# Scan stage: residual added in TensorE's accumulator, closing norm applied by ScalarE

**Profile.** The page is one execution under the profiler, slowest core; times in us unless marked ns, Lnnn a source line. Parts: engine busy times, 40 slices in busy tenths (PEclk is TensorE's granted clock), DMA queues, the critical chain, the costliest instruction groups (busy, mean ns, idle before and its releaser), DMA issues. The chain is left out here.

```text
span 2710.8 us, 49483 instructions
## 1 busy us (share of the span) xinstructions
PE 2163.6 (80%) x19467; PEld 1333.7 (49%) x19467; DVE 1956.2 (72%) x3337; ACT 1395.6 (51%) x2141; POOL 1370.4 (51%) x1035
## 2 busy tenths in 40 slices
PE   4999767776378899999889998999999986875703
PEld 1555545554156566666445554555545443553303
DVE  5775547887566466666478888978889885897577
ACT  1556325554266533333277666566666662431496
POOL 3442345555333000000079889898988987664001
PEclk7999878787588899999899999999999999986857
DMA  5431000000344300000022222222222221000001
GB/s 150 98 89 41 1 5 9 9 8 2 77 107 109 93 5 1 1 1 1 23 66 81 77 72 74 71 78 73 85 72 66 77 71 52 16 9 9 0 0 31
DMA packets 130565, 129.51 MB, mean 48 GB/s; under 512 B 21904, under 2 KB 126112, under 8 KB 127136
## 3 DMA queue, kind: packets, MB, share of 16 engines
q1 hardware_dynamic: 126240, 125.56, 16.3%
q10 hardware_dynamic: 4096, 0.79, 0.2%
HBM read 109.73 MB, written 16.58 MB: 47 GB/s over the span
## 5 line engine op out<-in xcount | busy, mean ns | idle before, releaser
L2252 POOL TENSOR_TENSOR mam_h<-mam_h,mam_c_all 128x1024 f32<-128x1024 f32 x256 | 657.1, 2579 | 90.6 <-DVE mam_h L2324 90.6
L2324 DVE TENSOR_TENSOR_SCAN mam_h<-mam_decay,mam_ps_b 128x1024 f32<-128x1024 f32 x256 | 574.5, 2275 | 99.1 <-PE mam_ps_b L1954 97.0
L1954 PEld LDWEIGHTS mam_ps_b<-mam_diag,mam_duT 64*128 64x128 f32 x4096 | 252.9, 191 | 219.2 <-DVE mam_h L2324 129.4
L2144 ACT ACTIVATE mam_decay<-mam_delta,mam_a_neg 128x508 f32<-128x508 f32 x512 | 331.3, 710 | 32.8 <-DVE mam_h L2324 28.6
L1954 PE MATMUL mam_ps_b<-mam_diag,mam_duT 64*128 64x128 f32 x4096 | 298.7, 288 | 54.3 <-DVE mam_h L2324 42.6
L1973 PE MATMUL mam_ps_y<-mam_h,all_ident 64*64 64x512 f32 x2048 | 255.1, 614 | 14.0 <-POOL mam_h L2252 14.0
L792 DVE TENSOR_REDUCE at_top<-at_ps_s 128x4 f32<-128x512 f32 x256 | 169.1, 687 | 116.3 <-PE at_ps_s L521 112.8
L1516 ACT ACTIVATE moe_silu<-moe_ps_g 128x512 f32<-128x512 f32 x144 | 85.9, 597 | 227.1 <-PE moe_ps_g L1459 203.8
L665 ACT ACTIVATE at_e<-at_ps_e 128x512 f32<-128x512 f32 x256 | 145.4, 596 | 91.6 <-PE at_ps_e L521 87.4
L1471 PEld LDWEIGHTS moe_ps_d<-moe_w_down,moe_hidden 128*128 128x128 f32 x1152 | 139.8, 192 | 34.0 <-issue 34.0
L183 POOL TENSOR_TENSOR moe_after_rstd<-moe_after_var,all_minus_half 128x4 f32<-128x4 f32 x8 | 8.1, 1016 | 290.3 <-DVE moe_after_var L178 290.3
(11 more groups left out here) (359 smaller groups left out, 4600.4 us busy)
## 6 DMA issues: line engine op xcount, KB each, us to landing
mam_c_all<-mam_c_rows SPq DMA_DIRECT2D x256, 256.0 KB, 3.4
at_rows<-at_split SPq DMA_DIRECT2D x64, 192.0 KB, 3.0
at_q<-at_rows SPq DMA_DIRECT2D x32, 192.0 KB
at_k<-at_rows SPq DMA_DIRECT2D x32, 192.0 KB
at_q<-at_rows SPq DMA_DIRECT2D x32, 128.0 KB
at_k<-at_rows SPq DMA_DIRECT2D x32, 128.0 KB
all_x_all<-in_x SPq DMA_DIRECT2D x8, 256.0 KB, 4.4
at_q<-at_rows SPq DMA_DIRECT2D x32, 64.0 KB
```

What stands on the lines that cost most here:

```text
L1954: last = nc.tensor.matmul(ps_b[:, slot, odd, :, at // 2, x:x + HT], duT[r, d, s % DT, at, :], diag[r, chunk % SLOTS, at, :, :], start=True ...
L2144: last = nc.scalar.activation(decay[:, s % SLOTS, :, n, :, 1:T], src, ACT.Exp, scale=a_neg[:, d, s % DT, st:st + 1])
L2252: nc.gpsimd.tensor_tensor(flat(h[:, slot, :, :, :, :]), flat(h[:, slot, :, :, :, :]), flat(c_all[:, chunk, :, :, :, :]), ALU.mult).then_in ...
L2324: nc.vector.tensor_tensor_scan(row(h[:, s % H_SLOTS, :, :, :, :]), row(decay[:, s % SLOTS, :, :, :, :]), row(ps_b[:, s % 2, :, :, :, :]), ...
```

**Timings so far.**

- time, median of 3 runs: 2710.6 us (2710.46 to 2715.17)
- the profiled execution's own time: 2712.92 us
- its span: 2710.8 us
- busy, share of the span: PE 80%, DVE 72%, ACT 51%, POOL 51%
- 1500 to 1600 us, in the scan stage: PE 93.06, DVE 87.26, ACT 64.65, POOL 88.67 us busy of 100; granted clock 0.97

**Reference program.**

```python
def step(h, ins):                       # one direction, d_inner 256, 16 states
    d_t, B_t, C_t, u_t = ins
    dA = jnp.exp(d_t[:, :, None] * A)
    h = h * dA + (d_t * u_t)[:, :, None] * B_t[:, None, :]
    return h, jnp.einsum('bdn,bn->bd', h, C_t)
...
y = (y + u * Dp) * jax.nn.silu(z)
return jnp.einsum('bld,od->blo', y, outW)
...
y_fwd = _mamba_dir(x, ...); y_bwd = jnp.flip(_mamba_dir(jnp.flip(x, axis=1), ...), axis=1)
x = _layernorm(x + 0.5 * (y_fwd + y_bwd), axis=-1)
```

**Change tried.** The output's accumulation in PSUM gets one more product, twice the identity times the group's `x_all`, so that ScalarE's copy with the factor 0.5 gives the whole residual sum in `total`. VectorE's sum and the buffer `half` go. VectorE still takes the statistics. The norm is applied by ScalarE at step 11 instead of by VectorE at step 8, in nine operations: the negated mean, four that add it, four that multiply by the root.

```diff
+    def apply_on_scalar(self, nc, act, x, out, n, done):
+        act.wait_ge(self.rstd_ready, n + 1)
+        nc.scalar.activation(self.minus_mean[:], self.moments[:, :, 0], ACT.Copy, scale=-1.0).then_inc(self.shift_step, 1)
+        act.wait_ge(self.shift_step, n * (G + 1) + 1)
+        for b in range(G):
+            nc.scalar.activation(x[:, b, :], x[:, b, :], ACT.Identity, bias=self.minus_mean[:, b:b + 1]).then_inc(self.shift_step, 1)
+        act.wait_ge(self.shift_step, (n + 1) * (G + 1))
+        for b in range(G):
+            nc.scalar.activation(out(b), x[:, b, :], ACT.Copy, scale=self.rstd[:, b:b + 1]).then_inc(done, 1)
...
-        AT_GATE, AT_OUT, AT_TOTAL, AT_ROOT, AT_FINISH = 2, 4, 6, 7, 8
+        AT_GATE, AT_OUT, AT_TOTAL, AT_ROOT, AT_FINISH = 2, 4, 6, 7, 11
...
-                                                start=(b == 0 and o == 0), stop=(b == G - 1 and o == 2 * DT - 1), skip_group_check=True)
+                                                start=(b == 0 and o == 0), stop=False, skip_group_check=True)
                 if part == 1:
                     f.next()
-                    last.then_inc(filled, 1)
+                    nc.tensor.matmul(ps_t[:, bank, :], twice[:], x_all[:, n * G:(n + 1) * G, :], start=False, stop=True, skip_group_check=True).then_inc(filled, 1)
...
-                take(f, lambda src: nc.scalar.activation(half[:], src.rearrange("p (g d) -> p g d", g=G), ACT.Copy, scale=0.5))
+                take(f, lambda src: nc.scalar.activation(total[:], src.rearrange("p (g d) -> p g d", g=G), ACT.Copy, scale=0.5))
+
+            def finish(n):
+                after.apply_on_scalar(nc, act, total, lambda b: x_all[:, n * G + b, :], n, x_ready)
...
+                        if s == AT_FINISH and d == 0 and not first:
+                            finish(i - 1)
...
             halve(f)
+            finish(NG - 1)
+            act.wait_ge(x_ready, NG * G)
...
+            nc.vector.tensor_scalar(twice[:], c.ident[:], 2.0, None, ALU.mult).then_inc(prepared, 1)
...
                 dve.wait_ge(taken, copied)
-                nc.vector.tensor_tensor(total[:], half[:], x_all[:, bass.ds(n * G, G), :], ALU.add).then_inc(total_ready, 1)
-                dve.wait_ge(total_ready, n + 1)
                 after.take_moments(nc, steps, total[:])
-
-            def finish(n):
-                after.apply(nc, dve, total[:], lambda b: x_all[:, bass.ds(n * G + b, 1), :], n, x_ready)
-                dve.wait_ge(x_ready, n * G + G)
...
-                            if s == AT_FINISH:
-                                finish(i - 1)
```

More of the change, by code:

```diff
@@ L157, in __init__ @@
         self.rstd = m.sb(name + "_rstd", [T, G])
+        self.minus_mean = m.sb(name + "_minus_mean", [T, G])
         self.var_ready = m.sem(name + "_var_ready")
+        self.shift_step = m.sem(name + "_shift_step")
         self.stats_passed = m.sem(name + "_stats_passed")
@@ L1777, in mamba @@
         g = m.sb("g", [128, 2, DT, G, T])
-        half = m.sb("half", [T, G, D])
+        twice = m.sb("twice", [128, 128])
         total = m.sb("total", [T, G, D])
@@ L1805, in mamba @@
         g_ready = m.sem("g_ready")
-        total_ready = m.sem("total_ready")
         x_ready = m.sem("x_ready")
@@ L1811, in mamba @@
         PER = 2 * 10 + 2
-        PREPARED = 5 + len(LOG1P_PAIRS) + 2 * DT
+        PREPARED = 6 + len(LOG1P_PAIRS) + 2 * DT
         ALL_TAKEN = 2
@@ L2355, in _ @@
             total_of(steps, NG - 1, taken_by(NG - 1, fillings_before(1, S, False) + 1))
-            finish(NG - 1)
 def cross_attention(nc, stage, x_all, ctx_dram, c, p):
```

**Estimate beforehand.** No engine alone limits the scan stage; GpSimd and TensorE are nearly full. Idle of 7.49 us, less 3.5 (squares), less 1 (product), leaves 2 to 3 us, about 17 over seven groups, net 16: 2695 us, range 2682 to 2709.

**After the run.** About level: a run takes 0.32% less time than it did.

The changed kernel takes 2705.35 us (2703.09 to 2708.5, 8 runs) against 2711.56 us for the kernel before beside it: ratio 0.9968, 95% interval [0.9957, 0.9979]. By the medians it is faster by 6.2 us, where 16 us were forecast; the interval of the ratio stands for 5.7 to 11.7 us. The profiled execution has a span of 2704.4 us, against 2710.8 us before.

What follows compares the result with a forecast made beforehand.

Steps and rivals of the forecast that it cites:

- VectorE's extra work counts only where GpSimd starves: First direction of a group: of 8.68 us VectorE work removed, GpSimd sees at most 7.49 us; 2 to 3 us return.
- ScalarE's squares keep 3.5 us: First direction: the first polynomial step will wait for ScalarE's squares, keeping about 3.5 us of GpSimd's 7.49 us idle.
- the first scan gains about 2 us of the sum's 4.9: First direction: the scan's next driving product begins only at 1617.24, so removing VectorE's sum gains about 2 us, not 4.9.
- the product costs 1 us a group: TensorE's added 512-column product stands ahead of the driving products and squares, delaying both by about 1 us.
- The end of the stage: Last group: ScalarE's nine short operations and the product are exposed, costing an estimated 1 to 2 us.
- The sum: Total over the scan stage: 2 to 3 us in each of seven groups, about 17 us; net about 16 us.
- The strongest way to the other side: First scans already set by TensorE and ScalarE; product and ScalarE operations delay the decays: about 2720 us; slower had chance 0.09.
- the exclusion theory: Follow-up theory, no chance given: VectorE operations with all operands in SBUF do not run beside GpSimd's multiplications.

**Why the prediction was right in direction and range, and too large.**

A group of the scan stage has two directions; the close of the group before lies in the first. A first direction is measured here from one gating (VectorE's product of the scan's sum and the gate) to the next.

**Main cause.** By the medians the change won 6.2 us (2711.56 to 2705.35 us, ratio 0.9968 [0.9957, 0.9979]), and all that can be shown of it comes from moving the norm to ScalarE. With the norm alone moved the kernel took 2696.38 us against 2712.9 (0.9949 [0.9932, 0.9965]), and a first direction fell from 60.47 to 57.57 us, since GpSimd's gap of 3.00 us behind the norm went. With the sum alone moved to TensorE it took 2711.99 us (0.9999 [0.9987, 1.0012]). Beside the moved norm, the moved sum costs: a first direction takes 58.37 us, 0.80 us more than with the norm alone, and the kernel about 9 us more by the medians. The wait that the sum had held on VectorE went over to other operations, and TensorE's product came on top: with that product and VectorE's addition of epsilon (the small constant under the norm's root) left out a first direction took 57.50 us, no better than 57.57 us with the sum on VectorE.

**That VectorE's extra work counts only where GpSimd starves: right.** A first direction went from 60.47 to 58.37 us, 2.10 us for 8.68 us of VectorE work removed, within the 2 to 3 us a group forecast. GpSimd's two gaps there went from 4.49 + 3.00 to 2.40 + 3.48 us (1.61 us less), and the rest is GpSimd held up less by VectorE.

**That ScalarE's squares keep 3.5 us: wrong, though a gap of 3.48 us is there.** The preparation of the next direction has polynomial steps on VectorE, the first of which reads ScalarE's first square. With that square 0.8 us earlier the first polynomial step started earlier (its wait fell from 3.60 to 2.80 us) and took 2.86 instead of 2.06 us; gap and stretch stayed at 3.48 and 58.37 us. The step waits for the end of the GpSimd multiplication that it meets, not for the square. GpSimd then idles through the step's own 1.1 us and the scan behind it, 2.3 us. In the kernel with only the norm moved the first polynomial step took 1.23 us and there was no second gap: VectorE's sum had held GpSimd up, so that the step met GpSimd's root and a small product and no multiplication. The prediction counted that gap as kept in any case; it exists only because the sum had gone. That 2.10 us lies within the 2 to 3 us forecast is luck to this extent: the size of this term was right and its reason was not.

The Trainium skill, page "SBUF — State Buffer", section "Who interferes with whom", says that VectorE and GpSimd share a port pair as an exclusive lock, and that a VectorE instruction with two SBUF inputs meets it when GpSimd reads SBUF. The durations here agree: in the kernel before, the sum takes 4.87 to 4.89 us in six of seven groups, 1.01 us in the one group where it began just ahead of a GpSimd multiplication, and 0.69 us at the end, when GpSimd is done.

**That the first scan gains about 2 us of the sum's 4.9, since TensorE's driving product is not there: right in size (the gap went from 4.49 to 2.40 us), half the reason.** The addition of epsilon stepped into the sum's place as well. It takes 0.17 us beside an idle GpSimd and 2.09 us in the changed kernel, ending with GpSimd's multiplication. Without it the first direction stayed at 58.37 us, with the scan waiting 2.13 us for TensorE; with TensorE's product also gone the gap fell to 1.53 us and the stretch to 57.50 us. Two holders ended within 0.05 us of each other, and removing one shows nothing.

**That the product costs 1 us a group: near in the first direction, and blind to the second.** Its duration was right (1.02 us). With the addition of epsilon out of the way, leaving out the product brought a first direction from 58.37 to 57.50 us; with that addition in place, which hides it, leaving it out gave 0.1 us in three groups (58.37 to 58.23) and 0.9 us in the last three (57.48 to 57.50). What the forecast left out lies in the second direction, where nothing was changed: stretches of 54.93 us that took 56.5. The changed kernel has two of them and a last first direction of 61.12 us; with the sum alone moved there were four. In each of them the granted clock fell to 0.50, the lower of its two levels (1.2 of 2.4 GHz), 45 us behind the gating, where VectorE's last scans wait for TensorE. In the eight profiles they stand only in the four kernels with the product, eight of 28 second directions, and in none of the 28 of the others. But that the product lowers the clock is not shown: each kernel has one profile, from the first gating to the last the mean granted clock is 0.98 in all four with the product and in the kernel before, 0.99 to 1.00 in the other three, and over whole executions it was 0.887 to 0.893 in the eight runs of the changed kernel and 0.887 to 0.894 in the runs of the kernel before.

**The end of the stage: right.** Forecast 1 to 2 us more, measured 1.8 us (11.5 to 13.3 us from the last gating to the next stage).

**The sum.** Seven groups at 2.1 us are 14.7 us, near the 17 us forecast. The stage gave 10.95 us between the first and last gating, less 1.8 us at its end, or 9.2 us; the difference from 14.7 is mostly the long stretches: two second directions with 1.55 us too much each, and the last first direction with 2.75. The profiled spans differ by 6.4 us, and the 2.7 us between lie in stages that the change doesn't touch.

**The strongest way to the other side**, that the removed work only filled waits while the product and ScalarE's operations delay the rest, is what happened to one half of the change: the sum's removal. A cost of ScalarE's nine operations inside the stage is not to be seen: with them a first direction took 57.57 us, 2.90 us less, of the 3.00 us gap that could go.

Open: why a VectorE operation waits through three GpSimd instructions in one place and slips between two in another; and whether the product causes the clock's falls or moves them to where they cost.

**What to carry to other kernels.**

A duration on VectorE beside a busy GpSimd may be mostly waiting: compare it with the same instruction where GpSimd is idle (4.89 against 0.69 us) before counting it as work to be removed. If that wait is removed, the next operation of that kind may take it over (here the addition of epsilon, from 0.17 to 2.09 us), so look which one that is and what GpSimd does at that moment. And when a change has two halves, time each alone: here, by the medians, one brought about 16 us and the other took about 9 us back.

**What the runs showed of the hardware that was not expected.**

- An addition on 128x4 elements took 2.94 us (0.17 us alone) while GpSimd was multiplying, and ended with the multiplication; scans with one operand in PSUM (2.25 to 2.29 us) and the statistics (0.84 us for four; 0.87 us with GpSimd idle) kept their durations beside the same multiplications. The statistics have all their operands in SBUF, so the exclusion theory was worded too widely.
- The loser does not always wait for one instruction: with the norm alone moved, the sum that began at 1608.00 us ended at 1612.87, 0.55 us behind the third GpSimd instruction that it met (1609.98 + 2.34 = 1612.32), while the polynomial step at 1623.03 came in between two multiplications and stretched the pair from 4.68 to 5.68 us.
- A stretch with the same instructions took 54.93 us at a mean granted clock of 1.00 and also at 0.97 (1659.35 to 1714.28 in the changed kernel), but 56.47 us at 0.97 elsewhere: where in the stretch the clock falls decides whether it costs. In the eight profiles all eight second directions with the fall 45 us behind the gating took 56.47 to 56.57 us; the fourteen with the fall at 15 to 16 or 43 to 44 us took 54.92 to 55.26 us.
